# Rebuilding the start and the end of a graph layer: early gathers, dense work ahead of the branch, later scatter tables

## The chip, the cores and the metric

The kernel runs on one NeuronCore of a Trainium2 chip. The metric is the device time in microseconds of one execution. The kernel was timed three times before the change; the median counts. One more execution was profiled, and every row of a trace shown here is from that one.

## What is computed

One pre-norm graph layer on 100,000 nodes of 128 features, with 25,000 edges whose destinations are sorted:

```python
edge_index = jnp.stack([src, dst])
h = jnp.maximum(_layernorm(x, axis=-1), 0.0)
# _L0_gnn_ref(h, ...), with row = src, col = dst:
m_in = jnp.concatenate([h[row], edge_attr], axis=1)
messages = relu(m_in @ msg_w1 + msg_b1) @ msg_w2 + msg_b2
aggregated = segment_sum(messages, col, num_segments=100000)
u = relu(concatenate([h, aggregated], axis=1) @ upd_w1 + upd_b1)
x = x + (u @ upd_w2 + upd_b2)
```

Everything is float32.

## The kernel before

The nodes are cut into 49 groups of 2,048 (16 tiles of 128 rows), the edges into 49 groups of 512 (4 columns of 128). Group g handles 2,048 nodes densely, as if no node had an edge, and stores them to `out_dram`. Beside that it handles 512 edges: it gathers the rows of `x` for the sources (`xs`) and the destinations (`xd`), forms the messages, sums them over equal destinations with a scan along the sorted edges (`run`), and computes the finished rows of the destinations. The last edge of a run then overwrites its node's row in `out_dram` by a scatter; the other edges get an index out of bounds (`FAR`).

Each engine has an instruction list of its own, ordered by hand, and they meet in semaphores:

- GpSimd issues all gathers and scatters, one indirect DMA for each column of 128 edges: per group 4 for `xs`, 4 for `xd` (both L391) and 4 for `out_dram` (L396), so 12. The gathers of group g+2 come ahead of the scatter of group g-1. `xs` and `xd` have four buffers each. A scatter of group g waits for the edge rows (`v_oute`, L827 on VectorE) and for the landing of the dense store of the same group (`s_store`), since both write the same rows of the output.
- SyncE issues the plain loads and stores: a group of `x` (1 MB, L242), edge attributes and a mask row for each group (L296, L300), the dense store (L324), and a copy of the edge rows (L307).
- VectorE does the layer-norm statistics (L561), a short chain of small operations after them (`ln_*`), part of the normalizing (L705), the scan (L801) and the additions to the output (L777, L827).
- ScalarE does the square root of the chain (`root`), the rest of the normalizing (L453, L464) and the evacuations of PSUM. It also issues the weight loads (L476).
- TensorE transposes and multiplies; its order within a group is fixed in `group`.

The start before the change, in its order. GpSimd fills two columns of `dext`, then SyncE loads the sorted destinations, one row of 514 for each group of edges (47 rows in one DMA, L247, and the two end rows), the sources, and the first group of `x`. VectorE compares neighbours (L568), sums (L570), and TensorE adds over partitions; the result is `flags[0]`, "the edges are not sorted" (L572). SyncE, VectorE and GpSimd load that flag into a register and branch over a long sorting path, which isn't taken with these inputs. Only then VectorE makes the index tables (L615 to L647): float copies of sources and destinations, `same_next`, `mrow` (the scan's mask row), then, through TensorE transposes, `in_idx` (for the gathers), `out_idx` and `row_idx` (for the scatters) and `starts`. GpSimd starts the gathers when both halves of `in_idx` are there (`s_idx` 2). The dense statistics of group 0 follow on VectorE behind all tables. ScalarE starts the weight loads when the destinations have landed. The bias rows `c2` are split into three bfloat16 parts by VectorE (L745 to L766) ahead of group 0. A second flag (`flags[1]`, "a group's edges reach beyond the nodes stored so far") is computed with the tables, and GpSimd loads it and branches on it as the last thing it does (L427 to L429), after all scatters have landed.

Of the kernel before, what the change touches and what calls it, by code (L numbers as in the profile page):

```python
# [6 lines left out]
def bass_preln_gnn(  # L7
# [58 lines left out]
    NT = T + 2 * C  # L66

# [8 lines left out]
    with ctx:  # L76
# [21 lines left out]
        b1, b2, c1 = sb("b1", [D, 1]), sb("b2", [D, 3]), sb("c1", [D, 1])  # L98

        c2 = sb("c2", [3, 2 * D])  # L100
        c2_hi, c2_mid, c2_lo = (sb(n, [3, 2 * D], bf16) for n in ("c2_hi", "c2_mid", "c2_lo"))
        c2_rest, c2_rest2, c2_sum, c2_sum2 = (sb(n, [3, 2 * D]) for n in ("c2_rest", "c2_rest2", "c2_sum", "c2_sum2"))
# [3 lines left out]
        c2_rows = sb("c2_rows", [P, D])  # L106
# [41 lines left out]
        sf, df, wf = hsT[0:G, :], hdT[0:G, :], zT[0:G, :]  # L148
        same_next, bad, first = (uT[n][0:G, :, :].rearrange("g c p -> g (c p)") for n in range(1, Q))
# [3 lines left out]
        starts = sb("starts", [P, G, C])  # L153
        row_idx = sb("row_idx", [P, G, C], i32)
# [9 lines left out]
        bM, bE = ps("bM"), ps("bE")  # L164

# [27 lines left out]
        v_init = sem("v_init")  # L193

# [13 lines left out]
        attr_row = cmp_a[:, 0:DE]  # L208

# [18 lines left out]
        W_LOADS = 14 * 16  # L228

        def plus_c2(eng, t):  # L230

            n = t.shape[1]
            return eng.tensor_tensor(out=t, in0=t, in1=c2_rows[:, :].rearrange("p (a d) -> p a d", a=1).to_broadcast([P, n, D]),  # L233
                                     op=ALU.add)
# [5 lines left out]
        def _(sp):  # L240
# [13 lines left out]

            sp.wait_ge(s_fill, 2)
            load_keys(dst)
            load_src(src)
            load_x(0, 0)
# [3 lines left out]
            with sp.If(unsorted != 0):  # L262
# [19 lines left out]
                sp.wait_ge(s_dext, 96)  # L282
                sp.wait_ge(s_srow, 64)
            sp.wait_ge(s_dext, 48)
            sp.wait_ge(s_srow, 32)
            sp.sem_inc(s_sorted_keys, 1)
            load_x(GN, 1)
# [63 lines left out]
        def _(pool):  # L351
# [6 lines left out]
            pool.iota(gidx[:, :], pattern=[[0, 1]], base=0, channel_multiplier=1).then_inc(s_iota, 1)  # L358
            pool.memset(ident[:, :], 0.0).then_inc(s_ident, 1)
# [4 lines left out]
            pool.wait_ge(s_ident, 3)  # L364

            pool.wait_ge(s_flag, 1)
            unsorted = pool.value_load(flags[0:1, 0:1])
            with pool.If(unsorted != 0):
# [6 lines left out]
                with pool.Fori(0, GE) as c:  # L375
# [11 lines left out]
                    carry_wait(1)  # L387

# [10 lines left out]
            pool.wait_ge(s_idx, 2)  # L399
# [584 lines left out]
```

## Time and profile before

| | us |
|---|---|
| three runs | 835.86, 838.06, 842.51 |
| median | 838.06 |
| the profiled execution's own time | 837.04 |
| its span, first to last instruction | 835.1 |
| busy in the span: TensorE, VectorE, ScalarE, GpSimd | 754.3, 708.4, 638.4, 615.2 |
| mean granted TensorE clock (1 is 2.4 GHz) | 0.986 |

The span is what the trace covers; 1.9 us of the execution's time lie around it. Busy time of GpSimd counts an indirect DMA as long as the engine works on its descriptors, not until the data have landed, and leaves out the instructions between two DMAs.

### The profile page before, as it was taken

What the parts mean: (1) busy time and instruction counts of PE and PEld (TensorE: products, weight loads), DVE (VectorE), ACT (ScalarE), POOL (GpSimd) and SP (SyncE); (2) the same over time, 40 slices, a digit from 0 to 9 for tenths busy, and PEclk for the clock granted to TensorE, in tenths of its full rate; (3) what the DMA queues carried; (4) which work ended last, traced back from release to release, by engine and by line L of the source; (5) the groups of instructions that cost most, each with busy time, mean ns of one, the idle gap of its engine ahead of it and who ended that gap; (6) DMA issues with size and microseconds to landing.
All of it is one profiled execution on the core that took longest, in us unless ns stands there. A gap on an engine that the chain in (4) does not pass through costs nothing.

```text
span 835.1 us, 15380 instructions
## 1 busy us (share of the span) xinstructions
PE 754.3 (90%) x4288; PEld 558.3 (67%) x4337; DVE 708.4 (85%) x2598; ACT 638.4 (76%) x1426; POOL 615.2 (74%) x598
## 2 busy tenths in 40 slices
PE   1399999999999988998989999899999999899992
PEld 1277767777667766765767776676677767667761
DVE  4699999999898979978978997888789989789961
ACT  0388888888877867886868887788778878688870
POOL 1777777777777777777777777777777777777742
PEclk9999999999999999999999999999999999999996
DMA  5436576665666665566556656656755665576421
GB/s 188 129 122 216 174 245 210 221 228 182 233 212 196 224 223 189 191 228 220 185 175 238 234 192 227 217 183 212 244 184 186 242 223 184 203 239 210 174 114 55
DMA packets 75204, 165.99 MB, mean 199 GB/s; under 512 B 39361, under 2 KB 46796, under 8 KB 62708
## 3 DMA queue, kind: packets, MB, share of 16 engines
q1 hardware_dynamic: 54558, 128.46, 43.3%
q0 software_dynamic: 18816, 36.12, 15.1%
q8 instruction: 35, 0.57, 0.3%
q10 hardware_dynamic: 1750, 0.46, 0.2%
q14 instruction: 45, 0.37, 0.1%
HBM read 90.58 MB, written 76.86 MB: 200 GB/s over the span
## 4 chain that ended last, share of the span: by engine, by line
POOL 51%; issue 27%; PE 13%; DMA 4%; DVE 2%; ACT 1%; POOLq 0%; DVEq 0%; SPq 0%
POOL out_dram L396 19%; POOL xd L391 18%; POOL xs L391 14%; PE bO L882 3%; PE bP L870 3%; PE bT L861 2%; DMA xd<-in_x_dram,in_idx 2%; PE bM L926 1%; PE bP L912 1%; DMA flat<-in_dst_dram 1%; PE bE L882 1%; DMA out_dram<-xin 1%; PE bP L915 1%; PE bM L928 1%; DVE st L561 1%
## 5 line engine op out<-in xcount | busy, mean ns | idle before, releaser
L391 POOL DMA_INDIRECT xd<-in_x_dram,in_idx x196 | 217.4, 1109 | 59.7 <-issue 59.7
L391 POOL DMA_INDIRECT xs<-in_x_dram,in_idx x196 | 196.5, 1003 | 75.1 <-issue 58.8
L396 POOL DMA_INDIRECT out_dram<-xd,row_idx x192 | 196.3, 1022 | 68.3 <-issue 57.5
L882 PEld LDWEIGHTS bO<-U,uT 128*128 128x128 f32 x1568 | 200.7, 194 | 26.0 <-issue 24.0
L882 PE MATMUL bO<-U,uT 128*128 128x128 f32 x1568 | 209.4, 277 | 0.0
L870 PE MATMUL bP<-hT,U1a 128*128 128x512 f32 x392 | 203.7, 601 | 0.0
L453 ACT ACTIVATE y<-xin,shift,rstd 128x128 f32<-128x128 f32 x343 | 158.4, 491 | 0.0
L561 DVE BATCH_NORM_STATS2 st<-xin 128x6 f32<-128x128 f32 x784 | 156.1, 282 | 0.0
L777 DVE TENSOR_TENSOR xin<-bO,xin 128x512 f32<-128x512 f32 x196 | 134.4, 686 | 21.2 <-PE bO L882 20.9
L861 PE MATMUL bT<-ident,y 128*128 128x128 f32 x784 | 121.2, 278 | 32.2 <-ACT y L453 31.1
L501 ACT ACTIVATE uT<-bP,c 128x512 f32<-128x512 f32 x196 | 133.4, 681 | 20.9 <-PE bP L870 20.9
L861 PEld LDWEIGHTS bT<-ident,y 128*128 128x128 f32 x784 | 93.1, 143 | 65.1 <-ACT y L453 55.9
L705 DVE TENSOR_SCALAR y<-xin,mean,rstd 128x128 f32<-128x128 f32 x441 | 130.4, 360 | 5.5 <-DVE rstd L684 0.5
L448 ACT ACTIVATE hT<-bT 128x512 f32<-128x512 f32 x196 | 115.2, 588 | 8.3 <-PE bT L861 8.2
L870 PEld LDWEIGHTS bP<-hT,U1a 128*128 128x128 f32 x392 | 69.3, 193 | 53.0 <-issue 51.9
L464 ACT ACTIVATE ys<-xs,shift,rstd 128x128 f32<-128x128 f32 x196 | 80.8, 483 | 22.2 <-DVE shift L695 22.2
L561 DVE BATCH_NORM_STATS2 st<-xs 128x6 f32<-128x128 f32 x196 | 42.4, 281 | 52.2 <-DMA xd<-in_x_dram,in_idx 52.2
L464 ACT ACTIVATE yd<-xd,shift,rstd 128x128 f32<-128x128 f32 x196 | 85.6, 490 | 0.0
L480 ACT ACTIVATE st_root<-st_v 128x24 f32<-128x24 f32 (+2 forms) x50 | 11.1, 222 | 89.5 <-DVE st_v L665 89.5
L801 DVE TENSOR_TENSOR_SCAN run<-mask,run,bM 128x512 f32<-128x512 bf16 x49 | 62.7, 1280 | 13.2 <-PE bM L928 12.5
L233 DVE TENSOR_TENSOR xin<-xin,c_rows 128x1024 f32<-128x1024 f32 x49 | 59.9, 1222 | 0.0
L882 PEld LDWEIGHTS bE<-U,ueT 128*128 128x128 f32 x392 | 51.5, 192 | 1.8
(106 smaller groups left out, 927.1 us busy)
## 6 DMA issues: line engine op xcount, KB each, us to landing
xin<-in_x_dram SPq DMA_DIRECT2D x49, 1024.0 KB
out_dram<-xin SPq DMA_DIRECT2D x48, 1024.0 KB, 4.2
erow_dram<-xd SPq DMA_DIRECT2D x48, 256.0 KB
mask<-mask_dram SPq DMA_DIRECT2D x49, 128.0 KB
ea<-in_edge_attr_dram SPq DMA_DIRECT2D x49, 128.0 KB
xs<-in_x_dram,in_idx POOLq DMA_INDIRECT x196
xd<-in_x_dram,in_idx POOLq DMA_INDIRECT x196
out_dram<-xd,row_idx POOLq DMA_INDIRECT x192
```

Source lines behind the costliest of these rows:

```text
L391: pool.indirect_dma_start(t[:, c, :], None, x, bass.IndirectOffsetOnAxis(in_idx[:, g, n, c:c + 1], 0)).then_inc(s_src[g % R], 16)
L396: pool.indirect_dma_start(out, bass.IndirectOffsetOnAxis(table[:, g, c:c + 1], 0), xd[g % R][:, c, :], None, bounds_check=NODES - 1, oob_i ...
L448: return nc.scalar.activation(o, i, ACT.Relu, scale=SQD)
L453: last = nc.scalar.activation(y[s][:, j, :], xin[r][:, j, :], ACT.Identity, scale=rstd[s][:, j:j + 1], bias=shift[s][:, j:j + 1])
L464: last = nc.scalar.activation(tile[s][:, k, :], t[:, k, :], ACT.Identity, scale=rstd[s][:, T + j:T + j + 1], bias=shift[s][:, T + j:T + j ...
L501: nc.scalar.activation(uT[k][:, :, :].rearrange("d c p -> d (c p)"), bP[0][:, :], ACT.Relu, bias=c1[:, 0:1]).then_inc(a_u, 1)
L561: last = nc.vector.bn_stats(st[:, j, :], t[:, k, :])
L705: return V_.tensor_scalar(y[s][:, k, :], xin[r][:, k, :], mean[s][:, k:k + 1], rstd[s][:, k:k + 1], ALU.subtract, ALU.mult)
L777: V_.tensor_tensor(out=o, in0=bO[q % 2][:, :], in1=o, op=ALU.add).then_inc(v_out, 1)
L861: last = nc.tensor.transpose(bank[:, k * P:(k + 1) * P], t, ident[:, :])
L870: mm(bP[0][:, :], U1a[:, :], h[:, :], start=True, stop=True).then_inc(p_pre, 1)
L882: last = mm(bank[:, c * D:(c + 1) * D], u[:, c, :], U2[:, :], start=not biased, stop=not biased or c == 3)
```

## The change

Start:

- SyncE first loads the first 1,024 sources and destinations (16 rows of 128), before it waits for anything. VectorE turns them to float, TensorE transposes them, VectorE writes `first_idx`, and GpSimd gathers group 0 from it at once, and group 1 after five operations on the biases (`split_biases`).
- The load of the destinations is cut into 32 and 15 rows, and the first group of `x` goes ahead of the sources.
- The weight loads no longer wait for the destinations; there are 13 instead of 14. The split of the biases moves from VectorE to GpSimd, on 65 partitions instead of 3, and ScalarE copies the parts to rows 0, 32 and 64. GpSimd waits in it for all weights (`s_w`) and for two ScalarE copies (`s_v` 2).
- VectorE does the statistics and the chain of group 0 before it loads the flag and branches. The normalizing of group 0's first nine tiles moves to ScalarE.
- Behind the branch VectorE makes only `starts` and `in_idx`; the operations that lead to `out_idx`, `row_idx` and the second flag come after the edge chain of group 0, and their tables inside group 0 (`scatter_tables`), where TensorE waits for them before `update_edges` (`s_idx` 5). GpSimd waits for them ahead of the first scatter.
- The sorting path on GpSimd grows by 16 indirect DMAs, which gather the first two groups again.

End: GpSimd loads the second flag ahead of the first scatter, and branches on it right after it has issued the last scatters; the wait for their landing comes behind the branch.

```diff
 SyncE
             def load_keys(d):
-                mid = bass.AP(tensor=d.tensor, offset=d.offset + GE - 1, ap=[[GE, LAST - 1], [1, GE + 2]])
-                sp.dma_start(dext[1:LAST, :], mid).then_inc(s_dext, 16)
+                for a, b in ((1, 33), (33, LAST)):
+                    mid = bass.AP(tensor=d.tensor, offset=d.offset + a * GE - 1, ap=[[GE, b - a], [1, GE + 2]])
+                    sp.dma_start(dext[a:b, :], mid).then_inc(s_dext, 16)
...
+            for n, d in enumerate((src, dst)):
+                sp.dma_start(raw[n * AHEAD * C:(n + 1) * AHEAD * C, :],
+                             d[0:AHEAD * GE].rearrange("(m p) -> m p", p=P)).then_inc(s_raw, 16)
             sp.wait_ge(s_fill, 2)
             load_keys(dst)
+            load_x(0, 0)
             load_src(src)
-            load_x(0, 0)
...
             sp.sem_inc(s_sorted_keys, 1)
+            sp.sem_inc(s_gathered, 1)
             load_x(GN, 1)
...
 GpSimd
+            pool.memset(b2[:, :], 0.0).then_inc(s_zero, 1)
...
+            def split_biases():
+                pool.wait_ge(s_w, W_LOADS)
+                pool.wait_ge(s_v, 2)
+                pool.tensor_copy(c2_hi[:, :], c2[0:NB, :]).then_inc(s_c2, 1)
+                pool.wait_ge(s_c2, 1)
+                pool.tensor_tensor(out=c2_rest[:, :], in0=c2[0:NB, :], in1=c2_hi[:, :], op=ALU.subtract).then_inc(s_c2, 1)
...
+                pool.tensor_copy(c2_lo[:, :], c2_rest2[:, :]).then_inc(s_c2, 1)
+            pool.wait_ge(s_first, 1)
+            first_gather(0)
+            split_biases()
+            first_gather(1)
             pool.wait_ge(s_flag, 1)
             unsorted = pool.value_load(flags[0:1, 0:1])
             with pool.If(unsorted != 0):
...
-            pool.wait_ge(s_idx, 2)
-            for g in range(AHEAD):
-                gather(0, xs[g % R], g)
-                gather(1, xd[g % R], g)
-            pool.wait_ge(s_idx, 5)
+            pool.wait_ge(s_idx, 3)
             for g in range(G):
...
+                if g == 1:
+                    pool.wait_ge(s_idx, 5)
+                    pool.wait_ge(s_flag, 2)
+                    late = pool.value_load(flags[0:1, 1:2])
                 if g > 0:
                     pool.wait_ge(v_oute, g)
...
             scatter(LAST, out_idx)
-            for k in range(R):
-                pool.wait_ge(s_scat[k], 16 * C * (LAST // R + (k == 0)))
-            pool.wait_ge(s_flag, 2)
-            late = pool.value_load(flags[0:1, 1:2])
             with pool.If(late != 0):
...
+            for k in range(R):
+                pool.wait_ge(s_scat[k], 16 * C * (LAST // R + (k == 0)))
 ScalarE
-            act.wait_ge(s_dext, 48)
-            act.wait_ge(v_init, 4)
+            act.wait_ge(s_zero, 1)
+            act.wait_ge(v_init, 2)
...
+            act.wait_ge(s_ln, LN)
+            norm_tiles(0, 0, range(0, T // 2), True)
             act.wait_ge(p_hT, 1)
             relu_scaled(hT[0][:, :], bT[0][:, :]).then_inc(a_hT, 1)
-            act.wait_ge(s_ln, LN)
-            norm_tiles(0, 0, range(TV, T - 4))
+            norm_tiles(0, 0, range(T // 2, T - 4), True)
+            act.wait_ge(v_init, 5)
+            act.wait_ge(s_c2, 5)
+            for row, t in ((0, c2_hi), (32, c2_mid), (64, c2_lo)):
+                nc.scalar.activation(vb_parts[row:row + 1, :], t[row:row + 1, D:2 * D], ACT.Copy).then_inc(s_c2, 1)
...
 VectorE
+            dve.wait_ge(s_raw, 32)
+            nc.vector.tensor_copy(rawf, raw).then_inc(s_rawf, 1)
+            dve.wait_ge(s_first_ps, 1)
+            nc.vector.tensor_copy(first_idx[:, :, :, :].rearrange("p n g c -> p (n g c)"), bT[1][:, 0:FIRST]).then_inc(s_first, 1)
...
+            V_.tensor_tensor(out=first, in0=d_cur, in1=d_prev, op=ALU.not_equal).then_inc(s_idf, 1)
+            V_.tensor_copy(sf, srow[:, :]).then_inc(s_idf, 1)
+            V_.tensor_copy(df, d_cur).then_inc(s_idf, 1)
+            V_.tensor_tensor(out=mrow[:, :], in0=d_cur, in1=d_prev, op=ALU.is_equal).then_inc(s_mrow, 1)
+            index_table(0, starts[:, :, :], bM)
+            index_table(1, in_idx[:, :, 0, :], bO[0])
+            index_table(2, in_idx[:, :, 1, :], bO[1])
+            dve.wait_ge(s_gathered, 1)
...
                 add_out(g, k % R, 1)
+                if g == 0:
+                    scatter_tables()
 TensorE
+                if g == 0:
+                    index_columns(3, wf, bE)
+                    pe.wait_ge(s_bad, 2)
+                    mm(late_ps, ones[0:G, :], bad_sum[:, 1:2], start=True, stop=True).then_inc(s_flag_ps, 1)
...
                 def update_edges():
                     wait(pe, v_oute, g)
+                    if g == 0:
+                        pe.wait_ge(s_idx, 5)
```

## Rows read from the trace of the kernel before

**Rows 1.** The page's chain that ended last: shares of the span by engine.

```profile
POOL 51%; issue 27%; PE 13%; DMA 4%; DVE 2%; ACT 1%; POOLq 0%; DVEq 0%; SPq 0%
```

**Rows 2.** The page's costliest kind of group on GpSimd: busy us, mean ns, idle before.

```profile
L391 POOL DMA_INDIRECT xs<-in_x_dram,in_idx x196 | 196.5, 1003 | 75.1 <-issue 58.8
```

**Rows 3.** The waits of GpSimd over the whole span: total us, times, longest.

```profile
POOL out_dram L396 <- DMA out_dram<-xin: 16.9, 4, 9.2
```

**Rows 4.** Timeline of GpSimd, single DMAs from the first scatter to the last.

```profile
62.62 1.02 POOL L396 DMA_INDIRECT out_dram<-xd,row_idx  x1 [1.28 <-DMA out_dram<-xin]
...
67.82 0.99 POOL L391 DMA_INDIRECT xs<-in_x_dram,in_idx  x1 [0.30 <-issue]
...
779.89 1.03 POOL L391 DMA_INDIRECT xs<-in_x_dram,in_idx  x1 [0.31 <-issue]
...
825.20 0.98 POOL L396 DMA_INDIRECT out_dram<-xd,out_idx  x1 [0.30 <-issue]
```

**Rows 5.** Windows of the middle: us, busy by engine, granted clock, DMA share, GB/s.

```profile
80.00:120.00 40.00, 39.90 (x242) 30.60 (x243) 37.90 (x137) 34.84 (x78) 31.17 (x30) 1.00 0.59 198
```

**Rows 6.** Timeline of all engines, 0 to 40 us: start, us, instruction, idle before.

```profile
1.03 0.33 SPq L247 DMA_DIRECT2D flat<-in_dst_dram  x1
...
2.83 9.07 SPq L242 DMA_DIRECT2D xin<-in_x_dram  x3
8.35 0.39 ACTq L476 DMA_DIRECT2D W<-in_L_gnn_msg_w_dram  x1
8.35 0.68 DVE L568 TENSOR_TENSOR uT<-flat 49x512 f32<-49x512 int32 x1 [5.64 <-DMA flat<-in_dst_dram]
...
14.56 0.42 DVE L615 CAST hsT<-ueT 49x512 f32<-49x512 int32 x1 [4.30 <-issue]
...
15.93 0.36 ACTq L476 DMA_DIRECT2D c_rows<-in_L_gnn_upd_b_dram  x1
...
16.54 0.35 SPq L291 DMA_DIRECT2D mask_dram<-mrow  x1
...
17.57 1.73 POOL L391 DMA_INDIRECT xs<-in_x_dram,in_idx  x1 [15.67 <-DVE in_idx L622]
...
21.20 3.16 DVE L561 BATCH_NORM_STATS2 st<-xin 128x6 f32<-128x128 f32 x16
...
22.55 0.35 SPq L296 DMA_DIRECT2D mask<-mask_dram  x1
...
26.48 2.39 DVE L705 TENSOR_SCALAR y<-xin,mean,rstd 128x128 f32<-128x128 f32 x9
...
27.11 0.25 ACT L487 ACTIVATE c<-bE 3x128 f32<-3x128 f32 x1
...
28.84 0.71 PEld L861 LDWEIGHTS bT<-ident,y 128*128 128x128 f32 x4 [0.42 <-issue]
...
34.21 0.87 DVE L561 BATCH_NORM_STATS2 st<-xs 128x6 f32<-128x128 f32 x4 [5.33 <-DMA xd<-in_x_dram,in_idx]
...
39.83 1.11 PE L861 MATMUL bT<-ident,ys 128*128 128x128 f32 x4 [7.74 <-ACT ys L464]
```

**Rows 7.** The page's DMA issues: count, KB each, median us to landing.

```profile
out_dram<-xin SPq DMA_DIRECT2D x48, 1024.0 KB, 4.2
```

**Rows 8.** Windows of the start, same columns as in the middle.

```profile
3.00:8.00 5.00, 0.00 (x0) 0.00 (x0) 0.00 (x0) 0.00 (x0) 0.00 (x0) 1.00 0.68 236
...
11.00:21.00 10.00, 2.93 (x18) 2.43 (x18) 6.31 (x18) 1.28 (x1) 2.82 (x3) 1.00 0.81 254
```

**Rows 9.** The chain around VectorE's branch: start, us, what (DVEq is its sequencer).

```profile
10.88 0.07 DVEq L577
10.94 3.54 issue
```

**Rows 10.** Groups on TensorE, the same four matmuls, 39.8:44.3 us of the span.

```profile
L912 PE MATMUL bP<-eaT,W1b 128*128 128x256 f32 x4 | 1.9, 634 | 0.0
```

**Rows 11.** Groups on TensorE, the same four matmuls one group later, 56:60.5.

```profile
L912 PE MATMUL bP<-eaT,W1b 128*128 128x256 f32 x4 | 1.0, 380 | 0.0
```

More of the change, by code:

```diff
@@ L66, in bass_preln_gnn @@
     NT = T + 2 * C
+    NB = 65
+    FIRST = 2 * AHEAD * C
     LN = 12
@@ L146, in bass_preln_gnn @@
         far_flag = sb("far_flag", [G, 1])
-        sf, df, wf = hsT[0:G, :], hdT[0:G, :], zT[0:G, :]
-        same_next, bad, first = (uT[n][0:G, :, :].rearrange("g c p -> g (c p)") for n in range(1, Q))
+        dkey = hdT[0:G, :]
+        raw = run[0][0:FIRST, 0:P].bitcast(i32)
+        rawf = run[0][0:FIRST, P:2 * P]
         bad_sum = sb("bad_sum", [G, 2])
@@ L208, in bass_preln_gnn @@
         attr_row = cmp_a[:, 0:DE]
+        sf, df, wf, same_next, bad, first = (part[:, n, :] for n in range(6))
         def wait(eng, s, count):
@@ L454, in norm_tiles @@
                                                 scale=rstd[s][:, j:j + 1], bias=shift[s][:, j:j + 1])
+                    if first and j in (3, 7, TV - 1):
+                        last.then_inc(s_y, 1)
                     if j == 3 * T // 4 - 1:
@@ L757, in _ @@
-            dve.wait_ge(s_c2, 6)
-            V_.scalar_tensor_tensor(out=c2_sum2[:, :], in0=c2_mid[:, :], scalar=ident[0:3, 1:2], in1=c2_sum[:, :],
-                                    op0=ALU.mult, op1=ALU.add).then_inc(s_c2, 1)
-            dve.wait_ge(s_c2, 7)
-            dve.wait_ge(v_init, 6)
-            for n in range(5):
-                t, half = (vb_parts[0:3, :], slice(D, 2 * D)) if n == 4 else (c2_parts[0:3, n, :], slice(0, D))
-                last = V_.scalar_tensor_tensor(out=t, in0=c2_lo[:, half], scalar=ident[0:3, 2:3],
-                                               in1=c2_sum2[:, half], op0=ALU.mult, op1=ALU.add)
@@ L766, in _ @@
-            last.then_inc(s_c2, 1)
-            with_c2(0, 0)
+            V_.tensor_tensor(out=same_next, in0=d_cur, in1=d_next, op=ALU.is_equal).then_inc(s_idc, 1)
+            V_.tensor_scalar(bound[:, :], gidx[:, :], float(GN), float(GN), ALU.mult, ALU.add).then_inc(s_idc, 1)
+            V_.tensor_scalar(lastg[:, :], gidx[:, :], float(LAST), float(FAR), ALU.is_equal, ALU.mult).then_inc(s_idc, 1)
+            dve.wait_ge(s_idc, 4)
+            V_.tensor_scalar(bound[:, :], bound[:, :], float(NODE_LAST), lastg[:, 0:1], ALU.min, ALU.add).then_inc(s_idc, 1)
@@ L856, in _, with index_columns @@
             mm(bE[:, 0:D], W2T[:, :], U1b[:, :], start=True, stop=True)
-            mm(bE[0:3, D:2 * D], b2[:, :], U1b[:, :], start=True, stop=True).then_inc(s_v_ps, 1)
+            mm(bE[0:NB, D:2 * D], b2[:, :], U1b[:, :], start=True, stop=True).then_inc(s_v_ps, 1)
+            def index_columns(n, t, bank):
+                pe.wait_ge(s_idf, n + 1)
+                for c in range(C):
+                    last = nc.tensor.transpose(bank[:, c * G:(c + 1) * G], t[:, c * P:(c + 1) * P], ident[0:G, 0:G])
+                last.then_inc(s_idx_ps, 1)
             def transposed(bank, tiles):
```

223 lines of the change are left out of this document (109 added, 114 removed).

## Prediction

> **What bounds the kernel now.** I read the chain of the whole span first: half of it is GpSimd's instructions and another 27% the gaps between them [rows 1]. The group rows say what these are: a gather keeps GpSimd busy for 1.0 us, with 0.3 us of issue behind it [rows 2]. Then the waits: in the whole span GpSimd waited for dense stores four times, 16.9 us in all and at most 9.2 us at once [rows 3]. The timeline shows 1.28 us of that at the first scatter [rows 4]; the other three stand behind the last gather, after 790 us. So from the first scatter (62.62) to the last gather GpSimd runs without a pause. Its period is (779.89 - 67.82) / 44 = 16.18 us a group, the two times being the first gathers of groups 4 and 48 [rows 4]. TensorE is nearly full too (39.90 of 40 us) [rows 5], but it never made GpSimd wait in between, so GpSimd's pace carries any shift of the first scatter to the end. What happens to the total is therefore this: by how much does the first scatter come earlier, and what changes behind the last one (825.20) [rows 4].
>
> The first scatter needs two things: GpSimd done with the gathers of groups 0 to 3, and the dense store of group 0 landed, which TensorE and VectorE produce. GpSimd arrived 1.28 us early, so the store decided. I follow both.
>
> **GpSimd's side.** Before, it started at 17.57 [rows 6] and was ready at 62.62 - 1.28 = 61.3: 43.8 us for 32 gathers, 1.37 each.
>
> Its new start: SyncE can issue at about 0.8, since the DMA at 1.03 [rows 6] waited only for two small fills. Two 4 KB loads land at about 3.0 (bounds 2.3 and 5.2: the issue plus something, or the issue plus the 4.2 us of a 1 MB store [rows 7]). A float copy, a transpose and a copy back, at 0.15 to 0.3 us each, lead to 3.8. Group 0 is gathered by 3.8 + 8 x 1.37 = 14.8.
>
> Then `split_biases` stands in the queue, with the gathers of group 1 and all that follows behind it. It waits for `s_v` 2. In the trace the last copy of that pair ends at 27.36, which is 6.16 us after the dense statistics begin at 21.20 [rows 6]; the matmul chain between is the same. The statistics now come before the tables and wait only for `x` of group 0. That 1 MB was issued at 2.83; 1.2 MB were queued with it, the queues moved 236 GB/s from 3 to 8 us [rows 8], so it landed between 8 and 11. It is a little earlier in the queue now but shares it with the weights: 9.2 (bounds 8 and 11). So `s_v` at 15.4, a wait of 0.6. The weights: 14 issues took from 8.35 to 16.3 [rows 6], so 13 that begin at 1.5 end near 9 and should land by 12 to 14; they don't decide, but they could.
>
> Five GpSimd operations of 256 elements appear in no row; the nearest are VectorE's passes over 512 elements, 0.42 us for a copy and 0.68 for two inputs [rows 6]. I take 0.5 each, 2.5 in all (bounds 1.2 and 5). The Trainium skill (GPSIMD Engine Reference, "Elementwise — side-by-side cycle accounting") puts an elementwise add on GpSimd at about twice VectorE's time; by that the sum would be nearer 4 us, still inside these bounds.
>
> Flag load and branch: VectorE's branch is followed by 3.54 us in which the engine waits for nothing [rows 9], and it resumes at 14.56 although what it waits for was there. GpSimd hid its own behind the wait until 17.57. Now they lie bare, 0.6 us if the target is at hand, up to 4.1 if it isn't. I take 0.6: GpSimd's skipped path is much shorter than VectorE's. But it grows by 16 DMAs, and that is half of the second case below. The Trainium skill (Runtime: NRT & Kernel Launch, "Instruction fetch mechanics") says that a taken branch whose target isn't in the current window stalls for a fetch; it speaks against this change at this place, and for VectorE the 3.54 us agree.
>
> `s_idx` 3 is no wait (22 us, below). The second flag's load costs 0.5. Sum: 3.8 + 43.8 + 0.6 + 2.5 + 0.6 + 0.5 = 51.8, against 61.3.
>
> **The side of TensorE and VectorE.** Before, VectorE made all tables between 14.56 and 21.20 and then the dense statistics [rows 6]. Now: statistics 9.2, dense chain done 5.3 later as before (21.20 to 26.48) at 14.5, flag load and branch 0.6, the fetch again 3.5 [rows 9], so 18.6. Four passes until `mrow` took 14.56 to 16.54 [rows 6], two tables 1.0 more (17.57), a third 0.5: mask row at 20.6, tables at 22.1. The gathers of group 0 ended at 14.8 and have landed by then, even if the last is as late as before (8 us: 26 to 34.21). From the edge statistics to the first edge transpose TensorE needed 39.83 - 34.21 = 5.6 [rows 6], which gives 27.7.
>
> That isn't what comes last, though. TensorE starts group 0 only when the mask row and the edge attributes are in. The mask goes out and comes back: store issued 16.54, load issued 22.55, 6.0 us, at a time when the queues moved 254 GB/s [rows 6, 8]. The two next groups of `x`, which filled them, are now issued at about 9.5 and are through by 19.5. So 3.7 us for the store (bounds 2 and 6), and about 3.9 for the loads, by the 4.2 us of a far bigger transfer [rows 7]: 20.6 + 3.7 + 3.9 = 28.2. TensorE then does what it did between 28.84 and 39.83 - 7.74 = 32.09 [rows 6], 3.25 us. The edge transposes start at 31.4 instead of 39.83: 8.4 earlier.
>
> In the rest of group 0: ScalarE has no queue of normalizing in front of its copies (about 0.6 less, an estimate from the tight order behind 39.83). The four L912 matmuls took 1.9 us there against 1.0 a group later, 634 against 380 ns [rows 10, 11]: the engine had stood for 7.74 us before, and these are the durations of the lower of its two clock levels, 1.2 GHz, for about 4.4 us. Now it works on from 28.2 and only 1 us of that stretch remains, which saves 1.3. Against this VectorE makes two tables and two tiny operations in group 0 (0.5 + 0.5 + 0.3 = 1.3), which `update_edges` on TensorE waits for, and TensorE has 0.7 more of its own. Sum: 8.4 + 0.6 + 1.3 - 1.3 - 0.7 = 8.3. The wait for the store at the first scatter ends at 62.62 - 8.3 = 54.3, later than GpSimd's 51.8, so this side decides again. The c2 split that leaves VectorE is replaced by 3.3 us of table operations at the same place; that is a wash.
>
> **Behind it.** From 54.3 on nothing is changed: TensorE has kept its lead, GpSimd works through 16.18 us a group. At the end the load of the flag and the branch (0.5 together) no longer follow the last landing. The 8.9 us between the last scatter's end (825.20 + 0.98) and the span's end otherwise stay.
>
> Span: 835.1 - 8.3 - 0.5 = 826.3. Own time of the profiled execution 837.04 - 8.8 = 828.2; the median of the runs is 1.0 above that execution, so **829.3**, 1.0% below 838.06. A measurement here can't tell less than about 1% from nothing, and this sits on the edge.
>
> **Rivals.**
>
> 1. GpSimd comes second (29%). The branch costs it 3.5 more, or the biases wait for weights that land at 17, or the five operations take 5 us. 51.8 + 3.5 + 2 = 57.3 instead of 54.3, up to 59.5: gain 3.5 to 5.8, 832 to 834.5. For it: the grown skipped path. Against it: it needs two of these, since 2.5 us are spare.
>
> 2. More than forecast (18%): the mask's round trip takes 4 instead of 7.6 us, so that the tables (27.7) decide, or some of the 8.9 us at the end was the branch. Gain 10 to 13: 825 to 828.
>
> 3. The lead is given back (7%). Twelve DMAs of 1.0 us with 0.3 between them would be 15.6 us [rows 2]; the period is 16.18, so some are held up, and how many is not fixed. If the time won is run off in longer DMAs, 0.15 us more in each of 44 groups is 6.6. Then 835 to 838. Against it: GpSimd was never seen waiting in the middle [rows 3].
>
> 4. Slower (6%): `split_biases` takes the place of the old wait for the tables. If `s_v` comes at 27.4 as before, because the dense chain or the weights are held up by the fuller queues, the gathers of group 1 start at 27.4 + 5 and the first scatter at 27.4 + 5 + 11 + 4.1 + 22.6 = 70: 7.5 later, 845. It decides from an `s_v` of about 23 on with the fetch, 26 without. Against it: nothing that `s_v` needs stays behind the tables.
>
> **The numbers.** The forecast has 40%, spread over 827.5 to 831.5. Faster by over 1% means under 829.7: rival 2 and somewhat more than half of the forecast, 0.42. Slower by over 1% is a part of rival 4 and of what I haven't thought of, 0.05. The rest, 0.53, is within 1%. The range takes in the forecast, most of rival 2, rival 1 and the edge of 3: 825 to 835.5.
>
> **What would show it.** The first gather at 3.8; five operations on GpSimd at 15.4, and a gap around its branch of 0.6 or 4; VectorE resuming behind its branch at 18.6; the first edge transpose at 31 with the mask's load as what ended the wait; the first scatter at 54 with a wait in front of it that ends with the dense store; 44 periods of 16.18. The prediction fails if the weights land after 16, if the mask's trip doesn't shorten, or if the period in the middle moves by 0.1 us, which is 4.4 us in all.

## The result, and the profile after

The changed kernel takes 829.78 us (median of 7 runs, 828.37 to 832.82) where the kernel before took 837.39 in the runs beside it (7 runs, 835.58 to 842.51). The ratio is 0.9919, 95% interval 0.989 to 0.9947. The profiled execution of after is one of its longer ones: own time 831.82 us, span 830.1, mean clock 0.985. That is 5.0 us less span than before's 835.1, while the medians differ by 7.6.

The shares of the chain and the waits of GpSimd over the span, to be held against [rows 1] and [rows 3]; behind them the group of gathers:

```profile
POOL 50%; issue 27%; PE 14%; DMA 3%; DVE 2%; ACT 0%; POOLq 0%; SPq 0%; DVEq 0%
```

```profile
POOL out_dram L445 <- DMA out_dram<-xin: 20.2, 5, 9.2
POOL xs L386 <- DVE first_idx L614: 2.8, 1, 2.8
POOL xd L440 <- DMA out_dram<-xd,row_idx: 1.4, 1, 1.4
```

```profile
L440 POOL DMA_INDIRECT xd<-in_x_dram,in_idx x188 | 213.2, 1134 | 58.4 <-issue 56.7
```

Nothing of that looks like another kernel: GpSimd carries the end as before. The wait of 15.67 us for `in_idx` in [rows 6] has become one of 2.75 us for `first_idx`. The gathers of `xd` are 1134 ns long on the mean; hold that number beside the 0.95 us of most single rows below.

The timeline of the start, as in [rows 6]:

```profile
2.97 0.22 DVE L611 CAST run<-run 16x128 f32<-16x128 int32 x1 [1.08 <-DMA run<-in_dst_dram]
...
4.55 0.68 DVE L628 TENSOR_TENSOR flat<-flat 49x512 f32<-49x512 int32 x1 [0.21 <-DMA flat<-in_dst_dram]
4.75 1.50 POOL L386 DMA_INDIRECT xs<-in_x_dram,first_idx  x1 [2.75 <-DVE first_idx L614]
6.23 0.14 DVE L632 CAST flags<-bE 1x1 int32<-1x1 f32 x1 [0.28 <-PE bE L877]
8.86 3.19 DVE L621 BATCH_NORM_STATS2 st<-xin 128x6 f32<-128x128 f32 x16 [2.49 <-DMA xin<-in_x_dram]
...
15.54 0.40 POOL L393 CAST c_hi<-c 65x256 bf16<-65x256 f32 x1 [0.52 <-ACT c L536]
16.02 0.67 POOL L395 TENSOR_TENSOR c_rest<-c,c_hi 65x256 f32<-65x256 f32 x1
...
19.78 0.73 DVE L755 TENSOR_TENSOR flat<-flat 49x512 f32<-49x512 int32 x1 [5.50 <-issue]
...
21.94 0.35 SPq L307 DMA_DIRECT2D mask_dram<-mrow  x1
23.94 0.35 SPq L312 DMA_DIRECT2D mask<-mask_dram  x1
27.50 0.95 POOL L386 DMA_INDIRECT xd<-in_x_dram,first_idx  x1 [0.30 <-issue]
27.75 1.09 PE L894 MATMUL bT<-ident,y 128*128 128x128 f32 x4 [5.63 <-DMA ea<-in_edge_attr_dram]
28.76 0.96 POOL L440 DMA_INDIRECT xs<-in_x_dram,in_idx  x1 [0.30 <-issue]
30.77 1.06 PE L894 MATMUL bT<-ident,ys 128*128 128x128 f32 x4
```

The first gather stands at 4.75 instead of 17.57, the edge transposes at 30.77 instead of 39.83. GpSimd's branch lies between 27.50 and 28.76: the gap behind the DMA is 0.30 us, the same as between any two, so the branch shows no cost. VectorE's branch in the chain, beside [rows 9]:

```profile
14.62 0.07 DVEq L713
14.69 5.02 issue
```

GpSimd from the first scatter to the last, beside [rows 4]:

```profile
53.59 1.02 POOL L445 DMA_INDIRECT out_dram<-xd,row_idx  x1 [3.70 <-DMA out_dram<-xin]
58.79 1.00 POOL L440 DMA_INDIRECT xs<-in_x_dram,in_idx  x1 [0.30 <-issue]
...
775.30 1.02 POOL L440 DMA_INDIRECT xs<-in_x_dram,in_idx  x1 [0.30 <-issue]
...
820.54 0.98 POOL L445 DMA_INDIRECT out_dram<-xd,out_idx  x1 [0.31 <-issue]
```

The four rows hold the whole comparison. First scatter: 62.62 - 53.59 = 9.03 us won. First gather of group 48: 779.89 - 775.30 = 4.59. Last scatter: 825.20 - 820.54 = 4.66. So the start gained more than the span shows, and 4.4 us were given back between group 4 and group 48. There GpSimd issues 528 indirect DMAs in both kernels. Added up, they last 551.2 us before and 553.9 after, and the gaps between them 160.8 and 162.6. The first difference is longer DMAs; the second is almost all two waits, of 0.84 and 1.43 us, where the usual gap is 0.30.

What "longer" means is seen in single rows. Of some 530 indirect DMAs between 60 and 780 us, 43 took over 1.15 us (45 before), and all they took above 0.95 us sums to 35.5 us (33.8 before). Of the 43, 42 begin while one and the same VectorE instruction runs, the add of c2 (L242), or at most 0.03 us ahead of it, and all 42 end 0.82 to 0.90 us behind its end. In before it is 42 of 45, with L233. Two of these, in the timeline of after:

```profile
312.81 1.22 DVE L242 TENSOR_TENSOR xin<-xin,c 128x1024 f32<-128x1024 f32 x1
313.51 1.34 POOL L440 DMA_INDIRECT xd<-in_x_dram,in_idx  x1 [0.30 <-issue]
...
751.41 1.22 DVE L242 TENSOR_TENSOR xin<-xin,c 128x1024 f32<-128x1024 f32 x1
751.60 1.85 POOL L440 DMA_INDIRECT xd<-in_x_dram,in_idx  x1 [0.30 <-issue]
```

In the second pair the DMA begins 0.19 us into the add and ends at 753.45, which is 0.82 behind the add's end (752.63). In the first pair it begins 0.70 into the add, is shorter (1.34), and again ends 0.82 behind the add's end. In nearly every group one DMA is held by the add, and 32 of the 43 begin 0.18 to 0.23 us into it. Held DMAs make up 0.8 us of GpSimd's period of 16.28 us, in before too. Of the 4.4 us given back they explain only a part: their excess grew by 1.7 us (35.5 against 33.8), the two waits are another 1.7, and the rest is spread over the ordinary DMAs. This was in the profile of before, and I had not looked for it.

### The profile page after: what moved, and what is told of

The parts are those of the page before. It is cut to its first block, busy times and chain, and to the rows that moved or that the text cites. A ratio compares the mean times of both kernels' runs of the same rounds, so it can differ in the third digit from the quotient of the medians.

```text
span 830.1 us, 15389 instructions
## 1 busy us (share of the span) xinstructions
PE 754.4 (91%) x4289; PEld 558.9 (67%) x4338; DVE 702.9 (85%) x2579; ACT 645.0 (78%) x1441; POOL 618.5 (75%) x604
## 4 chain that ended last, share of the span: by engine, by line
POOL 50%; issue 27%; PE 14%; DMA 3%; DVE 2%; ACT 0%; POOLq 0%; SPq 0%; DVEq 0%
POOL out_dram L445 19%; POOL xd L440 18%; POOL xs L440 14%; PE bO L915 3%; PE bP L903 3%; PE bT L894 3%; DMA xd<-in_x_dram,in_idx 1%; PE bM L962 1%; PE bP L948 1%; PE bE L915 1%; DVE st L621 1%; DMA out_dram<-xin 1%; PE bM L964 1%; PE bP L951 1%; DMA xin<-in_x_dram 1%
## 5 line engine op out<-in xcount | busy, mean ns | idle before, releaser
L440 POOL DMA_INDIRECT xd<-in_x_dram,in_idx x188 | 213.2, 1134 | 58.4 <-issue 56.7
L440 POOL DMA_INDIRECT xs<-in_x_dram,in_idx x188 | 185.7, 988 | 57.3 <-issue 56.1
L501 ACT ACTIVATE y<-xin,shift,rstd 128x128 f32<-128x128 f32 x352 | 162.0, 490 | 0.0
L557 ACT ACTIVATE uT<-bP,c 128x512 f32<-128x512 f32 x196 | 133.5, 681 | 20.6 <-PE bP L903 20.6
L690 DVE TENSOR_SCALAR y<-xin,mean,rstd 128x128 f32<-128x128 f32 x432 | 128.3, 359 | 5.2
L242 DVE TENSOR_TENSOR xin<-xin,c 128x1024 f32<-128x1024 f32 x49 | 59.5, 1215 | 0.0
```

What stands on the lines that cost most here:

```text
L440: pool.indirect_dma_start(t[:, c, :], None, x, bass.IndirectOffsetOnAxis(in_idx[:, g, n, c:c + 1], 0)).then_inc(s_src[g % R], 16)
L501: last = nc.scalar.activation(y[s][:, j, :], xin[r][:, j, :], ACT.Identity, scale=rstd[s][:, j:j + 1], bias=shift[s][:, j:j + 1])
L557: nc.scalar.activation(uT[k][:, :, :].rearrange("d c p -> d (c p)"), bP[0][:, :], ACT.Relu, bias=c1[:, 0:1]).then_inc(a_u, 1)
L690: return V_.tensor_scalar(y[s][:, k, :], xin[r][:, k, :], mean[s][:, k:k + 1], rstd[s][:, k:k + 1], ALU.subtract, ALU.mult)
```

## The experiments

Theory A, formed from these rows: in the middle GpSimd is the bound only because one DMA in each group is held up by the add. The 9 us won at the start are real, and they would reach the end if no DMA were held. The rival, B: TensorE or the queues set the pace together with GpSimd, and the long DMAs are a symptom. double_add, half_bias and split_add ask how the hold works, stats_for_add which kind of operation holds. no_early_gather, short_skip, bias_on_pe_short, tables_ahead and one_load take the start apart, flag_at_end the end.

**bias_on_pe.** c2 is added for all four quarters by TensorE's bias matmul, as the other quarters had it before; VectorE's add is gone.

```
-                plus_c2(nc.vector, xin[r][:, 0:4 * QV, :]).then_inc(v_c2, 1)
-                output(bO[0], uT[0], False).then_inc(p_out, 1)
+                bias(bO[0], g)
+                output(bO[0], uT[0], True).then_inc(p_out, 1)
   (the same for bO[1], uT[1]; the wait for v_c2 is dropped)
```

> The changed kernel, but the constant c2 reaches all four quarters through TensorE's bias matmul; VectorE's add of xin and c2 (128x1024, both inputs in SBUF, 1.2 us a group) is gone. Theory A: in the changed kernel about 35 indirect DMAs on GpSimd take 1.8 us instead of 0.95, nearly all of them while that add runs, and this is what makes GpSimd's period 16.35 us in most groups and ran off 4.4 of the 9.0 us won at the start. Then the long DMAs go, the period falls to about 15.5 to 15.6 (TensorE gets 0.43 us more, 15.09 to 15.5), and the time to 800 to 810 us. Rival B: long DMAs come from full DMA queues: they stay, about 829 us.

Measured: 805.83 us (805.49 to 806.02, 4 runs), ratio to before 0.962 (0.9578 to 0.9661). Not one of the 544 DMAs between 60 and 780 us took over 1.15 us. TensorE is the bound, at 15.46 us a group. The window of the middle and GpSimd's waits:

```profile
400.00:440.00 40.00, 39.79 (x231) 30.20 (x234) 33.69 (x133) 34.36 (x78) 30.36 (x32) 1.00 0.63 217
```

```profile
POOL out_dram L445 <- DMA out_dram<-xin: 31.6, 6, 10.1
```

GpSimd waits longer for stores (31.6 us against 20.2), TensorE has hardly a gap, and the kernel is 24 us faster although TensorE does more work. The mean length of the `xd` gathers fell to 954 ns. Theory A holds in this: without the add no DMA is held, and GpSimd is the bound no more. The rival's full queues don't fit, since the queues move more here (217 GB/s in this window, 197 to 205 in the windows of after further down) and nothing is long.

**stats_for_add.** Six `bn_stats` of about the same total length stand where the add stood. The first eight tiles of each group get no c2 (upd_b2 is left out there).

```
-                plus_c2(nc.vector, xin[r][:, 0:4 * QV, :]).then_inc(v_c2, 1)
+                for j in range(6):
+                    last = nc.vector.bn_stats(fill[:, j, :], xin[r][:, j, :])
+                last.then_inc(v_c2, 1)
```

> The changed kernel, with VectorE's add of xin and c2 replaced by six bn_stats passes of about the same time in all (1.2 us), each with one input in SBUF, into a spare tile. upd_b2 is so left out of the first eight tiles of each group. Theory A (two SBUF inputs of VectorE hold up GpSimd's descriptors): the long DMAs go as without the add, GpSimd's period near 15.5, time 798 to 808. Rival C (it is VectorE's time, not the kind of operation, that sets the period): nothing changes, about 829.

Measured: 791.1 us (790.67 and 791.52), ratio 0.9443 (0.939 to 0.9496), below the 798 that I had named, since TensorE has no more bias matmuls than in after and keeps its 15.09 us a group; three DMAs a little long, 0.65 us in all. VectorE was as busy as in after (704.3 against 702.9 us). So it is not VectorE's load that counts. The add reads two operands from SBUF, the statistics one; but each of the six is also much shorter (0.27 us) than the add. The trace of bias_on_pe separates the two. There VectorE's additions to the output (L804) are adds of 128x512 and 0.69 us with one operand in PSUM, and 47 DMAs between 60 and 780 us begin inside them, most of them 0.23 us in. None of the 47 takes over 1.00 us:

```profile
492.85 0.69 DVE L804 TENSOR_TENSOR xin<-bO,xin 128x512 f32<-128x512 f32 x1
...
493.08 0.97 POOL L440 DMA_INDIRECT xs<-in_x_dram,in_idx  x1 [0.31 <-issue]
```

An add of the same size with both operands in SBUF does hold a DMA that begins inside it (split_add below, 1.32 us). So it is the two SBUF operands, not the length. The Trainium skill (GPSIMD Engine Reference, "Key points") says that GpSimd shares its interfaces to SBUF with VectorE, and that VectorE instructions with two SBUF inputs contend for them; the trace agrees: 1.85 us instead of 0.95 for a DMA that begins inside the add. The Trainium skill (SBUF — State Buffer, the box on the "DVE blocks DMA" trap) says that GpSimd can't write the descriptors of its DMAs while VectorE runs an operation of a two-port mode, with a copy as its example. The box doesn't speak of adds; this case shows a hold by one. Whether the DMA waits there to read its indices or to write its descriptors no run here separates.

**double_add.** A second add of the same size, into a buffer that nobody reads.

```
+                nc.vector.tensor_tensor(out=spare[:, :, :], in0=xin[r][:, 0:4 * QV, :], in1=<c2 as in plus_c2>, op=ALU.add)
                 plus_c2(nc.vector, xin[r][:, 0:4 * QV, :]).then_inc(v_c2, 1)
```

> The changed kernel with a second add of xin and c2 of the same size in front of the first, into a spare tile nobody reads. VectorE gets 1.2 us more a group (14.3 to 15.5, still under GpSimd's 16.35). Theory A: one indirect DMA is held for longer or a second one is held: 0.9 to 1.2 us more for most groups, 850 to 880 us. Rival B (DMA queues): no change of the long DMAs, about 830.

Measured: 848.04 us (845.81 and 850.27), ratio 1.0123 (1.0059 to 1.0187), just below the range that I had named. 45 DMAs are long, as before, but now by 56.4 us. 36 of them begin 0.45 us or more into the first add, most about 0.95, and wait for the second too, as here, where the DMA ends at 687.61, 0.83 us behind the end of the second (686.78):

```profile
684.44 1.21 DVE L688 TENSOR_TENSOR spare<-xin,c 128x1024 f32<-128x1024 f32 x1
685.39 2.22 POOL L441 DMA_INDIRECT xd<-in_x_dram,in_idx  x1 [0.30 <-issue]
685.57 1.21 DVE L243 TENSOR_TENSOR xin<-xin,c 128x1024 f32<-128x1024 f32 x1
```

**half_bias.** TensorE adds c2 to the first quarter, VectorE's add is left for the second alone.

```
-                plus_c2(nc.vector, xin[r][:, 0:4 * QV, :]).then_inc(v_c2, 1)
-                output(bO[0], uT[0], False).then_inc(p_out, 1)
+                plus_c2(nc.vector, xin[r][:, 4:8, :]).then_inc(v_c2, 1)
+                bias(bO[0], g)
+                output(bO[0], uT[0], True).then_inc(p_out, 1)
```

> The changed kernel with c2 on TensorE for the first quarter and VectorE's two-input add only for the second (128x512, about 0.6 us). If an indirect DMA is held for as long as the add runs, the holds shrink from 0.9 to about 0.3 to 0.45 us and TensorE pays 0.22 us a group: 808 to 815 us. If a hold costs the same whatever the add's length: about 829.

Measured: 797.87 us (797.38 to 798.10, 4 runs), ratio 0.9528 (0.9503 to 0.9554). Better than I had expected, and the fastest kernel here that does the whole work. One DMA of 545 is long; TensorE is the bound at 15.30 us a group. My first reading was that a short add holds nothing. It is wrong, as the next experiment and this kernel's one long DMA show, which began 0.10 us ahead of the add:

```profile
503.24 1.65 POOL L440 DMA_INDIRECT xs<-in_x_dram,in_idx  x1 [0.30 <-issue]
503.34 0.68 DVE L242 TENSOR_TENSOR xin<-xin,c 128x512 f32<-128x512 f32 x1
```

**split_add.** The kernel after with the add cut in two and nothing else changed.

```
-                plus_c2(nc.vector, xin[r][:, 0:4 * QV, :]).then_inc(v_c2, 1)
+                plus_c2(nc.vector, xin[r][:, 0:4, :])
+                plus_c2(nc.vector, xin[r][:, 4:8, :]).then_inc(v_c2, 1)
```

> The kernel after, with its one add of c2 over 128x1024 split in two adds of 128x512 that stand one behind the other on VectorE; the work is the same, and no bias matmul is added to TensorE. Theory S: the hold of GpSimd's DMAs depends on the length of the single instruction, since with one add of 0.68 us in each group only one DMA of all took over 1.15 us. Then two short adds hold nothing (0 to 5 long DMAs), TensorE is the bound at the 15.1 us a group seen with the statistics in place of the add, and the time is 790 to 793 us. Theory T: it is the time that VectorE spends without a pause in adds with two operands in SBUF that counts, 1.36 us here against 0.68. Then there are some 40 long DMAs again, as with the undivided add, and the time is 826 to 833 us. A time between, 797 to 815, would mean that the gap between the two adds lets some DMAs through.

Measured: 808.69 us (806.74 to 810.17, 4 runs), ratio 0.9664 (0.9626 to 0.9702). Neither theory: there are 43 long DMAs as in after, but most take 1.32 us instead of 1.86, and their excess is 17.4 us instead of 35.5. The period of GpSimd falls from 16.28 to 15.80. A held DMA of it, with both adds in one row:

```profile
569.37 1.29 DVE L242 TENSOR_TENSOR xin<-xin,c 128x512 f32<-128x512 f32 x2
569.56 1.32 POOL L440 DMA_INDIRECT xd<-in_x_dram,in_idx  x1 [0.31 <-issue]
```

The DMA begins 0.19 us into the first add again and ends at 570.88. The first add takes 0.68 and ends at 570.05; the DMA ends 0.83 behind that. So it waited for the add in whose time it began and went on while the second ran. One reading fits the single holds: the last 0.83 us of a DMA can't begin while such an add runs, and it reaches that part a little over 0.1 us after its start. So it is held when it begins inside an add or just ahead of one. That doesn't say which add of a pair lets it go. In split_add 29 DMAs began 0.18 to 0.23 us into the first add, and all went on at its end; of the 16 others that were held, one began 0.22 us in and the rest 0.02 ahead of the pair or 0.28 us and more into it, and all of them waited for both adds. In double_add the 8 that began 0.19 to 0.20 us in went on at the first add's end, and the 36 from 0.45 us on waited for both, though the earliest of these began 0.77 us before the first add ended, as this one, which ends at 438.87:

```profile
435.69 1.22 DVE L688 TENSOR_TENSOR spare<-xin,c 128x1024 f32<-128x1024 f32 x1
...
436.14 2.73 POOL L441 DMA_INDIRECT xd<-in_x_dram,in_idx  x1 [0.30 <-issue]
...
436.82 1.22 DVE L243 TENSOR_TENSOR xin<-xin,c 128x1024 f32<-128x1024 f32 x1
```

So it isn't only a DMA that comes late in the first add that meets the second, and what decides it stays open. half_bias was free of holds mostly because its DMAs didn't begin where an add could hold them: beside its adds they began 0.7 to 0.2 us ahead of the add's start or 0.6 to 0.8 us behind it, with the one exception shown. What sets these distances wasn't tested. I suppose that where GpSimd is the bound, the other engines follow its DMAs, so that the add meets the same place in their row each time, and that with TensorE as the bound they settle elsewhere.

**before_bias_on_pe.** The same edit as bias_on_pe, made in the kernel before.

> The kernel before the change, with c2 on TensorE for all four quarters and without VectorE's two-input add. Theory A: the same gain as on the changed kernel, and since TensorE is then the bound, all of the start's 9 us stay: 805.8 + 9 = 813 to 816. If the start were worth only what the changed kernel shows (7 to 8), 812.5.

Measured: 815.12 us (814.80 to 815.24, 4 runs), ratio 0.9733 (0.9694 to 0.9771). With a middle that can't give anything back, the change at both ends is worth 815.12 - 805.83 = 9.3 us, beside the 9.03 that the first scatters show. From the first scatter to the last it is 742.5 us in before_bias_on_pe and 742.1 in bias_on_pe, so nothing is given back. They ran on different chips, each beside runs of the kernel before with a median of 837 to 838. The runs of a kernel with no held DMA, or with next to none, lie within 0.9 us (five kernels), where those of before spread over 7 and four runs of split_add over 3.4. That suggests that the spread comes from the holds too; nothing tests it by itself.

**no_early_gather.** `first_gather(0)` and `first_gather(1)` are left out of GpSimd's queue, and the four first groups are gathered from the tables (`gather(0, ...)`, `gather(1, ...)`) behind the wait for `s_idx` 3.

> The changed kernel without its early gathers: groups 0 and 1 are gathered from in_idx after the three tables, all else stays. Theory A: first gather at about 23 instead of 4.75; its data land near 35 to 38, the first edge transpose at 41 to 43 instead of 30.8, the first scatter 11 to 13 us later than 53.6, and 839 to 843 us (or a little less where the middle gives some back). Rival D (the start's lead is not worth anything because the period in the middle settles the end): about 830.

Measured: 841.13 us (838.41 to 844.67, 10 runs), ratio 1.004 (1.0018 to 1.0063). The first gather stands at 21.83 and the first scatter here, with no wait for a store, so GpSimd's side is the later one:

```profile
64.64 1.02 POOL L442 DMA_INDIRECT out_dram<-xd,row_idx  x1 [0.30 <-issue]
```

That is 11 us behind after. The early gathers carry the whole gain. Without them the rest of the change makes the kernel 3 us slower than before: the tables come 4.3 us later (21.83 against 17.57) and the first scatter 2.0.

**short_skip.** Nine of the ten blocks of VectorE's sorting path are left out. With this input the path isn't taken, so that only the length of the jump changes.

```
-                for b in range(SB):
+                for b in range(1):
                     dve.wait_ge(r_blk, 16 * (b + 1))
```

> The changed kernel, with one of the ten blocks left in VectorE's sorting path, which is skipped with these inputs (with unsorted edges the ranks would be wrong). Theory F: the 5.0 us after VectorE's branch are a fetch of instructions that lie too far ahead; with a short path they go, mrow and the tables come 5 us earlier, TensorE starts group 0 near 24 to 25 instead of 27.8, the first scatter stands 2.5 to 3.7 us earlier (then GpSimd's own chain, ready at 49.9, is last), 825 to 828 us. Rival: the stall belongs to the register load or the branch itself and stays; 829.8.

Measured: 829.42 us (825.86 to 830.02, 4 runs), ratio 0.9891 (0.9846 to 0.9936). The idle time at the branch falls from 5.50 to 1.08 us:

```profile
15.38 0.68 DVE L755 TENSOR_TENSOR flat<-flat 49x512 f32<-49x512 int32 x1 [1.08 <-issue]
```

The stall is the price of a long jump. The first scatter came at 51.68, 1.9 earlier and not the 2.5 to 3.7 that I had named, and GpSimd no longer waited for the store there. The middle took nothing of it: the last scatter came at 818.63, also 1.9 earlier, with the same period of 16.28 us, and the profiled execution took 829.91 us where that of after took 831.82. The medians, 829.42 of 4 runs and 829.78 of 7, don't show the 1.9 us, and with ranges of about 4 us each they don't exclude it. So what the middle gives back isn't a fixed share of what the start wins.

**bias_on_pe_short.** short_skip and bias_on_pe together, to see what the stall costs where nothing is given back. Again nine of ten blocks of the untaken path are left out.

> c2 on TensorE for all quarters and the short skipped path on VectorE together (one of ten blocks of the sorting path is left). TensorE is the bound from group 0 on, so all of the 2.9 us by which it starts group 0 earlier should show: 802 to 804 us. If the middle gives it back as in the changed kernel: 805.5.

Measured: 802.22 us (801.84 to 802.63, 4 runs), ratio 0.958 (0.9554 to 0.9606): 3.6 us below bias_on_pe. TensorE begins group 0 at 24.14 us instead of 28.38, 4.2 earlier, and nearly all of that reaches the end.

**tables_ahead.** The scatter tables are made ahead of the edge statistics, with their index matmuls, as the kernel before had it.

> The changed kernel with out_idx, row_idx and the second flag made before the edge statistics of group 0, as before the change. Theory: the edge chain comes 3.9 us later, so the edge transposes start at about 34 instead of 30.8 (the mask's trip hid some of it), group 0 loses its 1.3 us of table work and its wait in update_edges, the first scatter is 1 to 2.5 us later, 830 to 832 us. Rival: the move is worth its full 5 us, 835.

Measured: 833.71 us (829.40 to 838.15, 10 runs), ratio 0.9963 (0.9937 to 0.9989). The first scatter comes 2.4 us later (55.99), and the median is 3.9 us above that of after, more than the 830 to 832 that I had named. The last scatter comes only 0.6 us later, and the intervals of the two ratios touch, so that the first scatter shows that later tables help, and the time doesn't show by how much.

**one_load.** Rows 1 to 47 of the keys are loaded by one DMA again, with the counts of `s_dext` to match.

```
-                for a, b in ((1, 33), (33, LAST)):
+                for a, b in ((1, LAST),):
```

> The changed kernel with the destinations' rows 1 to 47 in one DMA again. In the trace of before these 47 packets left one after the other until 7.2 us on one DMA engine, and the destinations landed at 8.3. Then x of group 0, whose packets for that engine stand behind them, lands 1 to 2 us later than 8.84, the flag at 8.5 to 10 instead of 6.2; the whole start moves by 1 to 2 us and the time by about as much: 831. If x isn't held up: 829.8.

Measured: 832.17 us (830.10 to 836.45, 10 runs), ratio 0.9946 (0.9926 to 0.9967). The first pass over the destinations waits until 9.97 instead of 4.55:

```profile
9.97 0.68 DVE L628 TENSOR_TENSOR flat<-flat 49x512 f32<-49x512 int32 x1 [5.91 <-DMA flat<-in_dst_dram]
```

The first scatter is 1.5 us later (55.07) and the last 2.3. The split of this load, which the prediction left out of its sum, is a part of the gain. The Trainium skill (DMA: Bandwidth & Descriptors, "How many engines") makes the number of engines of a transfer the largest one up to 16 that divides its rows, so one for 47, and 16 and 15 for the 32 and 15 rows here. The trace agrees in the time, with 5.4 us between the landings; no view shown counts the engines.

**flag_at_end.** GpSimd's second flag is read and branched on behind the last scatters' landing, as before.

```
-                    late = pool.value_load(flags[0:1, 1:2])
...
+            for k in range(R):
+                pool.wait_ge(s_scat[k], 16 * C * (LAST // R + (k == 0)))
+            late = pool.value_load(flags[0:1, 1:2])
             with pool.If(late != 0):
```

> The changed kernel with the second flag loaded and branched on after the last landing, as before. From the last scatter's end to the span's end 9.0 us instead of 8.6; in the time nothing that can be measured.

Measured: 832.75 us, one run, which says nothing of so small a difference by itself. Its span does: from the end of the last scatter (821.52) to the end of the span it is 831.1 - 821.52 = 9.6 us, in after 8.6, in before 8.9. So the flag's load and branch cost 0.3 to 1.0 us at the end, by which pair is taken.

## Why the prediction was right

The start was forecast by the right mechanism and nearly in size: a first scatter at 54.3 that waits for the dense store, and it came at 53.59 with that wait. The middle wasn't. That the time came within 0.5 us (829.3 for 829.78) is luck. For the profiled execution the forecast had 828.2 us, and it took 831.82, since the middle, put at no change, cost 4.4 us there. The forecast then added 1.0, because the median of before lay 1.0 above its profiled execution; that of after lies 2.0 below. And the gain, forecast as 8.8, is 7.6 by the medians, from a before that came out at 837.39 instead of 838.06. One of the prediction's own signs of failure, a period in the middle that moves by 0.1 us, came true.

- **First gather.** Forecast 3.8, came 4.75. The loads landed at 2.97 as forecast (3.0), and the copy that GpSimd waits for ended at 3.63 + 0.18 = 3.81, also as forecast. GpSimd's first DMA then began 0.94 us after it, which I hadn't counted, and took 1.50 us; in before it began 0.29 us after its indices, and took 1.73.
- **Gathers.** I had 1.37 us each from the mean of the start before, which held long DMAs. After, 8 took 10.27 us (1.28 each), and GpSimd had finished the gathers of groups 0 to 3 at 49.9 instead of 51.8.
- **`split_biases`.** Five operations, 2.5 us busy (3 x 0.394 + 2 x 0.667), 2.8 with the gaps; forecast 2.5, and the wait for `s_v` 0.5 instead of 0.6. I had bounded it by rows of 512 elements and missed the nearer ones, the same five passes on VectorE in the kernel before:

```profile
38.03 0.28 DVE L745 CAST c_hi<-c 3x256 bf16<-3x256 f32 x1
38.35 0.41 DVE L747 TENSOR_TENSOR c_rest<-c,c_hi 3x256 f32<-3x256 f32 x1
```

  Twice those would be 2 x (3 x 0.28 + 2 x 0.41) = 3.3 us, by the factor of two of the Trainium skill (GPSIMD Engine Reference, "Elementwise — side-by-side cycle accounting"). GpSimd needed 1.4 and 1.6 times VectorE's durations here, so at this size the page's factor is too high.
- **Dense statistics.** Forecast 9.2, came 8.86; `s_v` 15.4.
- **VectorE's branch.** Forecast 3.5, took 5.02. It is the largest error on the way to the mask row, which was issued at 21.94 instead of 20.6. short_skip shows that the length of the skipped path causes nearly all of it. The Trainium skill (Runtime: NRT & Kernel Launch, "Instruction fetch mechanics") says that a taken branch stalls for a fetch when its target lies outside the window already fetched; the trace agrees, with 5.50 us idle over the long path and 1.08 over the short one.
- **GpSimd's branch.** Forecast 0.6, no more than the ordinary 0.30 us between two DMAs can be seen. I had worried about its grown path. Why it costs nothing where VectorE's costs 5 us no run here tests.
- **The mask's trip.** Forecast 3.7 + 3.9, came 2.0 + 3.8: the store was issued at 21.94, the load at 23.94, and TensorE began at 27.75. It made good what the branch had cost. TensorE's start was forecast for 28.2, the edge transposes for 31.4, and they came at 30.77.
- **Group 0 on TensorE.** The slow matmuls were to save 1.3 us, with 1 us of their stretch left. More of it was left: the four that [rows 10] shows at 634 ns now take 526, and 380 a group later. Over the same matmuls, from the first edge transpose to the end of the pair behind these four, it is 4.1 us instead of 5.0, so about 0.9 saved. The granted clock that the windows print is 1.00 there, before and after, so the lower level is read from the durations alone.

```profile
L948 PE MATMUL bP<-eaT,W1b 128*128 128x256 f32 x4 | 1.5, 526 | 0.0
```

  From the edge transposes to the first scatter it took 22.82 us, 22.79 before, and 22.9 by the forecast: the four small terms that it had there cancel, and what they came to did too.
- **First scatter.** Forecast 54.3, came 53.59, with the store as what ended the wait, of 3.70 us where I had 2.5.
- **The middle.** Forecast at 44 x 16.18 as before. It took 44 x 16.28, and 4.4 us were given back in the profiled execution; by the medians it is some 1.7 (9.3 of before_bias_on_pe against 7.6). That is rival 3, to which I gave 7%. Longer DMAs, its mechanism, are 2.7 us of the 4.4 in the trace, where it had 6.6; two waits, which it didn't have, are nearly all the rest. Its argument, "some are held up, and how many is not fixed", was there, and I didn't go on to ask what holds them.
- **The end.** Forecast 0.5, measured 0.3 (8.9 to 8.6) by one pair and 1.0 by the other.

The forecast's gain at the start (8.3) was too low by 0.7, and its rigid middle was wrong. Rival 1 failed since the branch cost nothing, rival 4 since `s_v` came on time, rival 2's short trip came halfway.

One reading of a view deserves a correction. I took TensorE as nearly full from the window 80:120 [rows 5]. It is, there, and not later; in after, the same view further on:

```profile
100.00:140.00 40.00, 39.90 (x241) 30.37 (x242) 37.70 (x132) 34.42 (x78) 31.17 (x30) 1.00 0.61 205
...
600.00:640.00 40.00, 37.43 (x221) 28.19 (x222) 35.30 (x129) 32.57 (x74) 31.30 (x29) 1.00 0.59 197
```

Until about group 12 TensorE works off a supply of gathered groups at 15.09 us each, and then it has used it up and follows GpSimd, at 16.2 on the mean. One window isn't the middle.

## What to carry to other kernels

Where an engine's queue sets the period, look at the spread of its single instructions, not only at their mean: 43 of 531 DMAs, most of them nearly twice as long as the rest, pointed to an edit of three lines that is worth four times this whole change (797.87 us against 829.78). An early start is sure to be worth its whole length only where the middle is rigid (by the medians 9.3 us with TensorE as the bound, 7.6 with GpSimd); ask first which engine would be the bound if no instruction were held. And a VectorE operation with two SBUF inputs beside a stream of GpSimd DMAs is costly by where it stands and how long each instruction is: in this kernel to cut it in two was worth 21 us, and to give half of it to TensorE, which seemed full, 32.

## What was not expected of the hardware

- A DMA that GpSimd starts during the 1.22 us add ends 0.82 to 0.83 us behind the add's end, whether it begins 0.19 or 0.70 us into it; one that begins 0.18 us or more ahead of it takes its usual 0.95 to 1.0. Adds of 128x512 with one operand in PSUM hold none (47 DMAs began inside them in bias_on_pe, at most 1.00 us each).
- Of two adds that follow each other without a gap, a DMA that begins about 0.2 us into the first goes on at its end (1.32 us with two adds of 0.68, with one exception of 30); one that begins 0.28 us or more into it waits for both (1.82 us with two of 0.68, 2.1 to 2.9 with two of 1.21). Why is open.
- The stall at VectorE's branch isn't fixed: 3.54 us before, 5.02 after, about 1 with a short path. At GpSimd's branch none shows.
